# LoRA mixture: two blocks of 128 features at a time, products grouped by form

## What was changed

The 4 x 8 blocks become one sequence of 16 pairs that runs through the borders of the chunks. TensorE issues, for a pair: the `w1` products of both blocks of the next pair (`wide`), the 64-row products of both (`first` of the next pair and `second` of this one in turn), the four 64-column products of the pair before, and its `w2` products. `p_h` has four banks instead of two, and the buffers of the gelus and their sums four slots. The bias products of a chunk follow its last pair, and the last product of a chunk (`outer`) moves behind the `w1` products two pairs into the next chunk. ScalarE and VectorE follow in pairs, and their loops over chunks are written out. The four rounding steps of a chunk are spread over three pairs. In the diff, most lines that are taken out are left out, as they stand in the kernel above.

```diff
@@ -2424,114 +2424,158 @@
         k.prefix = "lmm_"
         sem = semaphores(nc, ctx, k.prefix, "first second gelued weighed summed low2 out z2 outer added f8_step")
-        hh = sb(k, ctx, "hidden", [P, 2, 2, CH])
-        hs = sb(k, ctx, "hidden_sum", [P, 2, CH])
+        G, PAIRS = M // 2, NCH * M // 2
+        hh = sb(k, ctx, "hidden", [P, 4, 2, CH])
+        hs = sb(k, ctx, "hidden_sum", [P, 4, CH])
         zz = sb(k, ctx, "z2", [P, CH])
-        p_h = ps(k, ctx, "p_h", [P, 2, CH])
+        p_h = ps(k, ctx, "p_h", [P, 4, CH])
         p_l = ps(k, ctx, "p_l", [P, CH])
         p_y = ps(k, ctx, "p_y", [P, H2, CH])
         bias1 = k.vec(L + "b1")
         block = ctx.enter_context(nc.Block())
+        def blocks(g):
+            return [(2 * g + i, (2 * g + i) % M, (2 * g + i) % 4) for i in range(2)]
+        def gelus(g, j, i):
+            return 4 * g + 2 * j + i + 1
         @block.tensor
         def _(pe):
...
+            def wide(g):
+                c = g // G
+                for i, (n, m, slot) in enumerate(blocks(g)):
+                    if g >= 2:
+                        pe.wait_ge(sem["gelued"], gelus(g - 2, 1, i))
                     for a in range(H2):
...
+                        pe.matmul(p_h[:, slot, :], w1[:, a, ts(m, P)], k.h[:, a, ts(c, CH)], start=a == 0, stop=False, skip_group_check=True)
+            def first(g, i):
+                n, m, slot = blocks(g)[i]
+                pe.matmul(p_h[:, slot, :], b1[0:ER, ts(m, P)], z[0:ER, ts(g // G, CH)], start=False, stop=True, skip_group_check=True).then_inc(sem["first"], 1)
+            def second(g, i):
+                n, m, slot = blocks(g)[i]
+                pe.wait_ge(sem["gelued"], gelus(g, 0, i))
+                pe.matmul(p_h[:, slot, :], b1[ER:P, ts(m, P)], z[ER:P, ts(g // G, CH)], start=False, stop=True, skip_group_check=True).then_inc(sem["second"], 1)
+            def third(g):
+                c = g // G
+                for i, (n, m, slot) in enumerate(blocks(g)):
+                    if m == 0 and c >= 1:
+                        pe.wait_ge(sem["z2"], c)
                     for j in range(2):
...
+                        pe.wait_ge(sem["weighed"], gelus(g, j, i))
+                        mm = pe.matmul(p_l[ER * j:ER * j + ER, :], a2[:, m, :], hh[:, slot, j, :], start=m == 0, stop=m == M - 1, skip_group_check=True)
                     mm.then_inc(sem["low2"], 1)
...
+                for n, m, slot in blocks(g):
+                    pe.wait_ge(sem["summed"], n + 1)
+                    if m == 0 and c >= 1:
+                        pe.wait_ge(sem["added"], c)
                     for o in range(H2):
...
+                        mm = pe.matmul(p_y[:, o, :], w2[:, m, ts(o, P)], hs[:, slot, :], start=m == 0, stop=False, skip_group_check=True)
                     mm.then_inc(sem["out"], 1)
...
+            def biases(c):
                 for o in range(H2):
                     pe.matmul(p_y[:, o, :], bias2[:, ts(o, P)], rT[:, ts(c, CH)], start=False, stop=False, skip_group_check=True)
+            def outer(c):
                 pe.wait_ge(sem["z2"], c + 1)
                 for o in range(H2):
                     mm = pe.matmul(p_y[:, o, :], b2[:, ts(o, P)], zz[:, :], start=False, stop=True, skip_group_check=True)
                 mm.then_inc(sem["outer"], 1)
+            keep_warm(pe, k, p_h[:, 0, :], 2)
+            pe.wait_ge(s_w, 96)
+            wide(0)
+            for i in range(2):
+                first(0, i)
+            for g in range(PAIRS):
+                if g + 1 < PAIRS:
+                    wide(g + 1)
+                if g % G == 1 and g >= G:
+                    outer(g // G - 1)
+                for i in range(2):
+                    if g + 1 < PAIRS:
+                        first(g + 1, i)
+                    second(g, i)
+                if g >= 1:
+                    third(g - 1)
+                    if g % G == 0:
+                        biases(g // G - 1)
+            third(PAIRS - 1)
+            biases(NCH - 1)
+            outer(NCH - 1)
         @block.scalar
         def _(act):
             act.preload_act_table(ACT.Gelu_apprx_tanh)
...
+            for g in range(PAIRS):
+                for j in range(2):
+                    for n, m, slot in blocks(g):
+                        act.wait_ge(sem["first"] if j == 0 else sem["second"], n + 1)
+                        if g >= 2 and j == 0:
+                            act.wait_ge(sem["low2"], n - 3)
+                            act.wait_ge(sem["summed"], n - 3)
+                        act.activation(hh[:, slot, j, :], p_h[:, slot, :], ACT.Gelu_apprx_tanh, bias=bias1[:, m:m + 1]).then_inc(sem["gelued"], 1)
         @block.vector
         def _(v):
...
+            def round_weights(c, part):
+                raw = f8_raw[:, ts(c, PART)]
+                if part or c:
+                    v.wait_ge(sem["f8_step"], 4 * c + part + (part > 1))
+                if part == 0:
+                    v.tensor_scalar(f8_ex[:, :].bitcast(I32), raw.bitcast(I32), 0x7F800000, None, ALU.bitwise_and).then_inc(sem["f8_step"], 1)
+                elif part == 1:
+                    v.tensor_scalar(f8_mg[:, :], f8_ex[:, :], FP8_MIN_NORMAL, FP8_MAGIC, ALU.max, ALU.mult).then_inc(sem["f8_step"], 1)
+                    v.wait_ge(sem["f8_step"], 4 * c + 2)
+                    v.tensor_tensor(f8_ex[:, :], raw, f8_mg[:, :], ALU.add).then_inc(sem["f8_step"], 1)
+                else:
+                    v.tensor_tensor(k.f8_weights[:, ts(c, PART)], f8_ex[:, :], f8_mg[:, :], ALU.subtract).then_inc(sem["f8_step"], 1)
+            def weigh(g, j, i):
+                n, m, slot = blocks(g)[i]
+                v.wait_ge(sem["gelued"], gelus(g, j, i))
+                v.tensor_tensor(hh[:, slot, j, :], hh[:, slot, j, :], wb[:, j, ts(g // G, CH)], ALU.mult).then_inc(sem["weighed"], 1)
+            def add_up(g, i):
+                n, m, slot = blocks(g)[i]
+                v.wait_ge(sem["weighed"], gelus(g, 1, i))
+                if g >= 2:
+                    v.wait_ge(sem["out"], n - 3)
+                v.tensor_tensor(hs[:, slot, :], hh[:, slot, 0, :], hh[:, slot, 1, :], ALU.add).then_inc(sem["summed"], 1)
+            def masked(c):
+                v.wait_ge(sem["low2"], M * c + M)
+                if c >= 1:
+                    v.wait_ge(sem["outer"], c)
                 v.scalar_tensor_tensor(out=zz[:, :], in0=p_l[:, :], scalar=2.0, in1=mk[:, ts(c, CH)], op0=ALU.mult, op1=ALU.mult).then_inc(sem["z2"], 1)
+            def add(c):
                 v.wait_ge(sem["outer"], c + 1)
                 v.tensor_tensor(k.x[:, :, ts(c, CH)], k.x[:, :, ts(c, CH)], p_y[:, :, :], ALU.add).then_inc(sem["added"], 1)
+            v.wait_ge(s_f8, 32)
+            for g in range(PAIRS):
+                for i in range(2):
+                    weigh(g, 0, i)
+                if g % G:
+                    round_weights(g // G, g % G - 1)
+                weigh(g, 1, 0)
+                weigh(g, 1, 1)
+                for i in range(2):
+                    add_up(g, i)
+                if g % G == 0 and g:
+                    masked(g // G - 1)
+                    add(g // G - 1)
+            masked(NCH - 1)
+            add(NCH - 1)
+            v.wait_ge(sem["f8_step"], 4 * NCH)
 def time_mixing(k):
```

More of the change, by code:

```diff
@@ L2434, in lora_moe @@
         block = ctx.enter_context(nc.Block())
+        def blocks(g):
+            return [(2 * g + i, (2 * g + i) % M, (2 * g + i) % 4) for i in range(2)]
+        def gelus(g, j, i):
+            return 4 * g + 2 * j + i + 1
         @block.tensor
         def _(pe):
[L2438 to L2447, removed]
-                    for a in range(H2):
[L2449 to L2457, removed]
@@ L2458, in third @@
                     for j in range(2):
-                        pe.wait_ge(sem["weighed"], 2 * (n + m) + j + 1)
-                        mm = pe.matmul(p_l[ER * j:ER * j + ER, :], a2[:, m, :], hh[:, m % 2, j, :], start=m == 0, stop=m == M - 1, skip_group_check=True)
+                        pe.wait_ge(sem["weighed"], gelus(g, j, i))
+                        mm = pe.matmul(p_l[ER * j:ER * j + ER, :], a2[:, m, :], hh[:, slot, j, :], start=m == 0, stop=m == M - 1, skip_group_check=True)
                     mm.then_inc(sem["low2"], 1)
-                    pe.wait_ge(sem["summed"], n + m + 3)
@@ L2463, in third @@
-                    if m == 0:
-                        pe.wait_ge(sem["added"], c + 1)
+                for n, m, slot in blocks(g):
+                    pe.wait_ge(sem["summed"], n + 1)
+                    if m == 0 and c >= 1:
+                        pe.wait_ge(sem["added"], c)
                     for o in range(H2):
-                        mm = pe.matmul(p_y[:, o, :], w2[:, m, ts(o, P)], hs[:, m % 2, :], start=m == 0, stop=False, skip_group_check=True)
+                        mm = pe.matmul(p_y[:, o, :], w2[:, m, ts(o, P)], hs[:, slot, :], start=m == 0, stop=False, skip_group_check=True)
@@ L2501, in _ @@
         @block.vector
```

## What the kernel has to compute

```python
probs = jax.nn.softmax(x @ W_r.T + b_r, axis=-1)
w_topk, idx_topk = jax.lax.top_k(probs, K)          # K = 2
base1 = x @ W1.T + b1
u1 = jnp.einsum('nd,erd->ner', x, A1)
for k in range(K):
    oh = jax.nn.one_hot(idx_topk[:, k], E, dtype=x.dtype)
    z1 = (u1 * oh[:, :, None]).reshape(N, E * R)
    h = act(base1 + z1 @ B1_rf * SCALING)           # gelu
    u2 = jnp.einsum('nf,erf->ner', h, A2)
    z2 = (u2 * oh[:, :, None]).reshape(N, E * R)
    y = h @ W2.T + b2 + z2 @ B2_rf * SCALING
    res = res + w_topk[:, k:k + 1] * y
```

## Baseline

| | |
|---|---|
| time, median of 3 runs | 3019.54 us (3011.57 to 3019.64) |
| profiled execution, time / span | 3013.81 us / 3012.0 us |
| busy in the span: TensorE, VectorE, ScalarE, GpSimd | 90%, 62%, 46%, 35% |
| granted TensorE clock, mean of the span | 0.973 |
| first product of the block `lmm_` / start of the last addition to x, 1.22 us long | 1303.0 us / 1509.13 us |
| TensorE busy in each of four windows of 48 us from 1304 to 1496 us, granted clock | 47.19 us, 1.00 |
| VectorE, ScalarE busy in the same windows | 21.1 to 22.4 us, 9.7 to 10.9 us |
| weighting and summing of a block on VectorE (mean of one), gelu on ScalarE | 0.69 us each |

### One profiled run, no edit

One profiled execution on the slowest core, in us unless ns is written; L12 is line 12 of the kernel. 1 busy time (PEld: TensorE's weight loads), 2 busy tenths in 40 slices (PEclk: granted clock), 3 DMA queues, 4 the chain that ended last, 5 costly groups with the idle time before them and its releaser, 6 DMA issues. The chain is left out here.

```text
span 3012.0 us, 51340 instructions
## 1 busy us (share of the span) xinstructions
PE 2706.9 (90%) x19376; PEld 1702.7 (57%) x19376; DVE 1878.8 (62%) x2536; ACT 1399.5 (46%) x2672; POOL 1042.2 (35%) x884
## 2 busy tenths in 40 slices
PE   7999997999989998899989877679988899899898
PEld 5999963466556647433346523236643555554687
DVE  3666646322258827444468779868944999996433
ACT  3333344122157747322257654557767566662223
POOL 1222210133226514000036400016601999991562
PEclk9999999999999999999999988899999999999999
DMA  4000004211110000200000000000011121113224
GB/s 160 22 24 24 17 7 147 90 46 46 56 51 2 2 23 2 88 1 0 0 23 2 16 0 0 0 23 2 2 43 38 60 83 70 72 48 115 64 88 151
DMA packets 77017, 128.96 MB, mean 43 GB/s; under 512 B 12112, under 2 KB 54736, under 8 KB 76304
## 3 DMA queue, kind: packets, MB, share of 16 engines
q1 hardware_dynamic: 67888, 101.78, 9.9%
q0 software_dynamic: 8928, 24.39, 2.5%
HBM read 107.40 MB, written 18.74 MB: 42 GB/s over the span
## 5 line engine op out<-in xcount | busy, mean ns | idle before, releaser
L3498 POOL TENSOR_TENSOR h<-ssm_u,ss_bc 128x1024 f32<-128x1024 f32 x88 | 205.8, 2360 | 0.0
L3461 ACT ACTIVATE ssm_p_h<-ss_delta,ss_decay 128x256 f32<-128x256 f32 x352 | 146.6, 464 | 123.9 <-DVE ctxT L3535 81.7
L3408 PE MATMUL ssm_p_y<-ctxT,ident 128*128 128x512 f32 x412 | 187.7, 595 | 0.0
L684 POOL TENSOR_TENSOR xw_prob<-xw_prob,xw_rsum 128x512 f32<-128x512 f32 x64 | 65.3, 1041 | 259.2 <-DVE xw_rsum L633 259.2
L3530 DVE TENSOR_TENSOR_SCAN ssm_p_h<-ssm_p_h,h 128x1024 f32<-128x1024 f32 x64 | 145.8, 2279 | 8.8 <-ACT ssm_p_h L3461 6.8
L3488 POOL TENSOR_TENSOR ctxT<-ctxT,ss_bc 128x1024 f32<-128x1024 f32 x50 | 117.5, 2358 | 19.6 <-DVE ctxT L3528 19.6
L3408 PEld LDWEIGHTS ssm_p_y<-ctxT,ident 128*128 128x128 f32 x412 | 76.5, 192 | 79.2 <-issue 78.5
L515 PE MATMUL xw_p_q<-h,xw_m_h 128*128 (+1 forms) x1024 | 118.6, 277 | 1.3 <-PEq L60 1.3
L3392 PE MATMUL ssm_p_h<-ssm_b_diagonal,ssm_uT 128*128 128x128 f32 x640 | 82.1, 283 | 41.7 <-DVE ctxT L3535 21.2
L515 PEld LDWEIGHTS xw_p_q<-h,xw_m_h 128*128 128x128 f32 x1024 | 115.5, 192 | 6.9 <-issue 6.9
L523 PE MATMUL xw_p_q<-xw_u,xw_vo_h 128*128 128x128 f32 x1024 | 117.1, 275 | 1.2 <-ACT xw_u L587 1.2
(11 more groups left out here) (878 smaller groups left out, 7235.1 us busy)
## 6 DMA issues: line engine op xcount, KB each, us to landing
ss_bc<-ss_bc_rows SPq DMA_DIRECT2D x24, 896.0 KB, 4.2
xw_ctx_rows<-in_ctx_rows SPq DMA_DIRECT2D x32, 256.0 KB, 2.6
ss_bc<-ss_bc_rows SPq DMA_DIRECT2D x8, 768.0 KB, 3.9
L3f_rows<-L3f_rows_out SPq DMA_DIRECT2D x16, 384.0 KB, 3.9
L0f_wg<-in_L_ffn_gate SPq DMA_DIRECT2D x9, 512.0 KB, 9.5
L0f_wu<-in_L_ffn_up SPq DMA_DIRECT2D x9, 512.0 KB, 9.4
L0f_wd<-in_L_ffn_down SPq DMA_DIRECT2D x9, 512.0 KB, 9.5
L0f_rows<-L0f_rows_out SPq DMA_DIRECT2D x16, 256.0 KB, 4.3
```

What stands on the lines that cost most here:

```text
L684: g.tensor_tensor(prob[:, n % 2, part, :], prob[:, n % 2, part, :], bcast(rsum[:, 1, part], 2, S2), ALU.mult).then_inc(sem["normed"], 1)
L3408: mm = pe.matmul(p_y[:, 2 * half:2 * half + 2, :].rearrange("p e t -> p (e t)"), k.ident[:, :], weighed[n % RING_W][:, ts(half, CH)], star ...
L3461: i = act.activation(out[:, ts(e, CT)], delta[:, e, ts(c, CT)], ACT.Exp, scale=decay[:, E4 * s + e:E4 * s + e + 1])
L3498: g.tensor_tensor(tiles(drive[n % RING]), u[:, c % 2, :, :], bcast(bcs[:, row_b(s), :], 1, E4), ALU.mult).then_inc(sem["driven_g"], 1)
```

## Measured

The kernel needs nearly the same time, 0.46% less.

| | before | after |
|---|---|---|
| time, median of 7 runs each | 3017.02 us (3011.57 to 3019.64) | 3003.29 us (2999.93 to 3005.45) |
| ratio, 95% interval | | 0.9954 (0.9945 to 0.9964) |
| span of the profiled execution | 3012.0 us | 2998.1 us |
| the stage: first `w1` product to the start of the last addition to x | 1302.96 to 1509.13, 206.2 us | 1301.82 to 1492.46, 190.6 us |

The kernel is 13.7 us faster by the medians; the interval is 11 to 17 us. The profiled stretch of the stage is 15.5 us shorter. These are the first product and the last addition of the kernel after (timeline: start, length, engine, line).

The account below looks back on a forecast made before the run. TensorE was taken to bound the stage; 8.8 us from halved form-change losses and about 7 us from chunk ends summed to 16 us less, giving 3003 us, between 2993 and 3011.

Parts of the forecast that it names:

- The steady term: In the stage's TensorE stream, two blocks per form halve the 0.55 us a block loses at form changes: 8.8 us.
- The chunk ends: At the stage's four chunk ends, about 9.6 us in all, one sequence with four banks saves about 7 us.
- No new wait: In the stage, ScalarE and VectorE have about 10 us per pair; the addition of x still ends before TensorE needs it.
- The rival: Successive pairs of 64-row products stop running side by side: 27 us more, about 3031 us; slower was given 0.04.
- The sum: Whole kernel: the gains in the stage together make it 16 us less.
- nothing outside the stage changes: Rest of the kernel: nothing outside the stage should change.

## Review

### Why the prediction was right

**The main cause.** The stage became 15.5 us shorter: 8.2 us come from fewer changes of form on TensorE, and 7.3 us from the chunk ends, which four banks and the one sequence took away. TensorE was the limit of this stage (busy 47.19 us in each window of 48), and it lost time whenever the form of its products changed between all 128 rows and columns, 64 rows, and 64 columns. With pairs it changes form half as often: a block takes 5.43 us instead of 5.70. A pair now loses 0.55 us against its 24 slots (one slot is the 0.43 us from one start to the next inside a form), the same that a single block lost against its 12, so the loss goes by the change and not by the product. Two runs show that it is the form and not something that came with it. With the grouping alone undone, with the blocks one by one in one sequence and with four banks, a block took 5.70 us again and the stage 198.9 us instead of 190.6. With the pairs kept, but the 64-column and `w2` products issued block by block, which makes two more changes of form a pair, a pair took 11.20 us instead of 10.85, which is 0.175 us for a change, and no matmul waited for another engine.

The Trainium skill says in "TensorEngine Tiling (Array Packing)", Key Properties, that changing the tiling mode, and not just the tile, drains TensorE. The trace agrees: successive groups of one form follow each other at 0.43 us a matmul, and the lost time stands only on the two sides of a change of form; the page gives no price for it.

TensorE's weight loads (PEld) in a block of the kernel before show where it is lost (start, length, idle time before it).

```profile
1333.91 0.19 PEld L2449 LDWEIGHTS lmm_p_h<-h,lm_w 128*128 128x128 f32 x1 [0.24 <-issue]
1334.86 0.18 PEld L2450 LDWEIGHTS lmm_p_h<-lm_z,lm_b 64*128 64x128 f32 x1 [0.76 <-issue]
...
1335.92 0.20 PEld L2460 LDWEIGHTS lmm_p_l<-lmm_hidden,lm_a 128*64 128x64 f32 x4 [0.76 <-issue]
...
1336.93 0.30 PEld L2466 LDWEIGHTS lmm_p_y<-lmm_hidden_sum,lm_w 128*128 128x128 f32 x2 [0.81 <-issue]
```

Within a form, weights are loaded during the product before: the load at 1333.91 serves the product at 1334.34. At a change, the first load of the new form begins only together with its own product (1334.86, 1335.92, 1336.93), after the loads stood idle for 0.76 to 0.81 us instead of 0.24. Whether the time goes to a drain as such or to this load, which no longer runs ahead, no run here separates; that the loss is smaller in front of the shorter loads of 64 columns (last section) speaks for a part of the load.

**The steady term.** The prediction halved the 0.55 us that a block loses at its changes of form, over 32 blocks, and got 8.8 us. Measured, the grouping gave 8.2 us in one sequence. The stage has a slow start at TensorE's lower clock (granted clock 0.50), which makes it 0.5 to 1.2 us longer in the profiled executions; without that the grouping gave 7.9 us. The difference to 8.8 has the expected sign and size: at the two ends of the sequence two blocks instead of one have 64-row products without a partner, for which 0.9 us had been estimated.

**The chunk ends.** The prediction took 7 us for the ends of the chunks, from unpaired 64-row products, more changes of form and the wait for a gelu behind two banks. The kernel before with nothing but four banks instead of two had a stage of 203.2 us instead of 206.2, so this gave 3.0 us, for a wait of 3.3 us in the profile. The one sequence gave 4.3 us more (203.2 to 198.9): 7.3 us together, or 3.5 and 4.4 us without the slow start. The order in which the parts are counted matters. With pairs, an end costs 2.4 us, as two blocks' products run alone there (with the pipeline of pairs emptied at each chunk, the stage took 198.0 us, 7.3 us more for three ends); block by block it costs 1.4 us (4.3 us for three ends). So grouping without the one sequence gave only 5.2 us (203.2 to 198.0), and the parts are worth more together than apart.

**No new wait.** The prediction saw enough time for ScalarE and VectorE, about 10 us a pair. After the change no matmul of the stage waits for either, and the addition to x, which VectorE now waits for up to 9.1 us, still ends in time.

**The rival.** The prediction's strongest case against the change was that two pairs of 64-row products in succession would no longer run side by side, which would have cost 27 us and led to 3031 us. They still do: in the trace after, eight such matmuls start two by two from 1328.11 to 1329.51, in four slots.

**What was slightly off.** The sum was 16 us. The stage gave 15.5 us (15.8 without the slow start), the medians 13.7 us (11 to 17 by the interval). In the sum, the 9.6 us that were left for the four chunk ends are 9.8 us by the same rows (206 less 182.4 and 13.8). That the forecast of 3003 us lies 0.3 us from the measured median is in part luck: it started from 3019.54 us, the median of three runs, where seven runs gave 3017.02, and a base 2.5 us too high made up for a gain 2.3 us too large.

The prediction held that nothing outside the stage changes. In the one profiled execution of each kernel the sublayer behind it took 209.4 us from its first product to the first of the next sublayer, against 208.6 us before. But the same stretch took 207.1 to 209.4 us in the profiles of the four other kernels, so this may be scatter. Ahead of the stage, where all six kernels run the same code, there is more of it: the first `w1` product starts between 1301.8 and 1306.7 us. Whether the missing 1.8 us were given back outside the stage, by the change, stays open.

### What to carry to other kernels

Where TensorE is the limit and mixes full products with products over half the rows or columns, put products of one form next to each other over two blocks: here each change of form that fell away was worth 0.175 us. Grouping makes the filling and emptying of such a pipeline dearer, so let it run through the outer loop as well; pairs emptied at each chunk gave back 7.3 us. A change this small in a program of 3000 us is better read from the stretch of its stage, where the expectations of all four runs were met within 0.7 us, than from the time, which scatters by 8 us: the two added changes of form made the stage 5.9 us longer and moved the median by 0.9 us.

### What the runs showed of the hardware

TensorE's 64-row products on the two halves of the array stay side by side for four slots in a row. The pairs start at 1328.11, 1328.64, 1329.07 and 1329.50 us: behind the first slot nothing is lost (0.43 us, as for full products).

A change of form costs on both of its sides. Behind the last product of the old form, 0.09 to 0.10 us pass before the new form starts. The first product of the new form then takes 0.10 us more than the next ones (0.53 us to the next start instead of 0.43), but only 0.05 us more where the new form has 64 columns (1335.92 to 1336.40), whose weight loads take 0.13 us instead of 0.19. So in the kernel before full to rows costs 0.20 us, rows to columns 0.15 us and columns to full 0.20 us, together the 0.55 us of a block. The run that issues the 64-column and `w2` products block by block adds columns to full and full to columns, 0.20 and 0.15 us by these parts; it measured 0.35 us.
